# Where the values are subtracted in a delta-rule recurrence: on TensorE with minus the identity, or on VectorE

**Trace summary.** The page is one execution under the profiler, slowest core; times in us unless marked ns, Lnnn a source line. Parts: engine busy times, 40 slices in busy tenths (PEclk is TensorE's granted clock), DMA queues, the critical chain, the costliest instruction groups (busy, mean ns, idle before and its releaser), DMA issues.

```text
span 750.0 us, 32897 instructions; the slowest of 8 cores (740.4 to 750.0 us)
## 1 busy us (share of the span) xinstructions
PE 581.5 (78%) x14459; PEld 400.7 (53%) x14459; DVE 588.2 (78%) x1294; ACT 301.2 (40%) x741; POOL 358.0 (48%) x467
## 2 busy tenths in 40 slices
PE   1469349969996899889968996989698978589455
PEld 0345227657764775467536753676467644465122
DVE  2677995798889889998799888979797859833673
ACT  2356205433534372436333732464335533323232
POOL 3023431442563567355755676456755574522342
PEclk9978667856888899999979998999899998669786
DMA  6500000010001000000200001000100010001001
GB/s 196 185 1 2 29 0 3 32 59 4 3 3 59 3 4 5 30 4 4 59 30 3 5 33 56 3 4 5 57 3 4 3 58 4 3 3 60 29 28 56
DMA packets 10461, 21.29 MB, mean 28 GB/s; under 512 B 976, under 2 KB 976, under 8 KB 10320
## 3 DMA queue, kind: packets, MB, share of 16 engines
q1 hardware_dynamic: 10320, 19.20, 7.9%
HBM read 15.01 MB, written 4.19 MB: 26 GB/s over the span
## 4 chain that ended last, share of the span: by engine, by line
DVE 46%; PE 24%; issue 12%; POOL 11%; ACT 5%; DMA 1%; POOLq 0%; SPq 0%; DVEq 0%; ACTq 0%
DVE inv L1090 12%; DVE outer L1086 11%; DVE acc L999 7%; PE bank L496 4%; PE bank L497 3%; PE bank L498 3%; PE bank L607 2%; PE chain_ps L543 2%; DVE inv L1070 2%; PE bank L531 2%; PE bank L589 2%; DVE inv_t L1096 2%; POOL neg_b_gram L1350 1%; DVE w_part L951 1%; POOL v_tok L356 1%
## 5 line engine op out<-in xcount | busy, mean ns | idle before, releaser
L999 DVE SCALAR_TENSOR_TENSOR acc<-raw,params,acc 128x256 f32<-128x256 f32 x288 | 146.1, 562 | 19.3 <-ACT acc L708 19.3
L1090 DVE TENSOR_TENSOR inv<-inv,outer 128x30 f32<-128x30 f32 (+14 forms) x240 | 103.5, 431 | 7.6
L1086 DVE TENSOR_TENSOR outer<-inv 128x30 f32<-128x30 f32 (+14 forms) x240 | 88.6, 369 | 6.8
L607 PE MATMUL bank<-w_f,late_rows 128*128 128x512 f32 x128 | 72.0, 698 | 9.4 <-ACT gate L733 8.9
L589 PE MATMUL bank<-w_o,o_gated 128*128 128x512 f32 x128 | 65.2, 636 | 10.4 <-issue 10.4
L743 ACT ACTIVATE u_sb<-chain_ps 128x128 f32<-128x128 f32 x64 | 17.9, 280 | 120.3 <-PE chain_ps L543 120.1
L531 PE MATMUL bank<-kq 32*32 32x64 f32 x2048 | 57.8, 226 | 7.4 <-issue 7.3
L1364 POOL TENSOR_TENSOR o_rstd<-o_var,minus_half 128x16 f32<-128x16 f32 x16 | 48.3, 3033 | 28.4 <-DVE o_var L1112 28.4
L739 ACT ACTIVATE rhs<-chain_ps 128x128 f32<-128x128 f32 x64 | 17.8, 279 | 93.3 <-PE chain_ps L543 93.2
L531 PEld LDWEIGHTS bank<-kq 32*32 32x32 f32 x2048 | 36.4, 107 | 31.8 <-issue 31.3
L543 PE MATMUL chain_ps<-rhs,inv_t 32*32 32x32 f32 x2048 | 32.0, 202 | 25.4 <-DVE inv_t L1101 20.1
(11 more groups left out here) (178 smaller groups left out, 1660.6 us busy)
## 6 DMA issues: line engine op xcount, KB each, us to landing
x_in<-in_x_dram SPq DMA_DIRECT2D x8, 512.0 KB, 3.9
late_rows<-in_x_dram SPq DMA_DIRECT2D x7, 512.0 KB, 4.8
out_dram<-late_rows SPq DMA_DIRECT2D x12, 256.0 KB, 2.2
late_rows<-in_L_attn_Wk_dram SPq DMA_DIRECT2D x4, 256.0 KB, 5.6
late_rows<-in_L_attn_Wq_dram SPq DMA_DIRECT2D x4, 256.0 KB, 7.7
late_rows<-in_L_attn_Wv_dram SPq DMA_DIRECT2D x4, 256.0 KB, 8.4
late_rows<-in_L_attn_Wg_dram SPq DMA_DIRECT2D x4, 256.0 KB, 8.7
z_q<-in_L_ffn_weight_dram SPq DMA_DIRECT2D x2, 512.0 KB, 6.6
```

The lines of the kernel that those rows point to most:

```text
L607: last = pe.matmul(b[:], x_dt[:, kc, P * n:P * n + P], w_f[:, kc], start=(kc == 0), stop=(kc == Q4 - 1))
L999: dve.scalar_tensor_tensor(a[:, m], r[:, m, j:j + G], conv_w[:, t, 2 * half + m, j:j + 1], a[:, m], ALU.mult, ALU.add).then_inc(conv_made. ...
L1086: dve.tensor_tensor(o, inv[:, j + 1:, j:j + 1].broadcast_to([P, n, j]), inv[:, j:j + 1, 0:j].broadcast_to([P, n, j]), ALU.mult).then_inc(s ...
L1090: dve.tensor_tensor(inv[:, j + 1:, 0:j], inv[:, j + 1:, 0:j], o, ALU.add).then_inc(s.sem, 1)
```

**Starting point.**

- median of 3 runs: 748.89 us
- profiled execution: its time, its span: 751.83 us, 750.0 us
- VectorE (DVE) busy: 588.2 us, 78%
- TensorE (PE) busy: 581.5 us, 78%
- GpSimd (POOL) busy: 358.0 us, 48%
- ScalarE (ACT) busy: 301.2 us, 40%
- copies z to rhs by ScalarE: 64 in 17.8 us, 279 ns each
- idle time of ScalarE before them: 93.3 us

**Reference program.**

```python
# x: (8, 2048, 512); 16 heads of 32; q, k, v: causal conv of 4 taps, silu, norm
def step(S, qkvb):
    q_t, k_t, v_t, b_t = qkvb
    err = (v_t - einsum('bhk,bhkv->bhv', k_t, S)) * b_t
    S = S + einsum('bhk,bhv->bhkv', k_t, err)
    o_t = einsum('bhk,bhkv->bhv', q_t, S)
    return (S, o_t)
...
x = x + layernorm(attn(layernorm(x)))      # attn: the scan, RMS norm, gate, Wo
x = x + layernorm(ffn(layernorm(x)))       # ffn: rows and weights quantised in blocks of 32
```

**Change tried.** In the groups 0 to 6, VectorE makes rhs as z_ps minus the values, at the start of slots 0, 3, 6, ... of its body; the product with minus the identity and ScalarE's copy are gone there. The last group is as before.

```diff
+        def apart_from_kv(g):
+
+            return g < groups - 1
+
...
-                pe.matmul(z_ps, minus_ident[:], kv_tok[p][:, :, c], start=True, stop=False, skip_group_check=True)
+                if not apart_from_kv(g):
+                    pe.matmul(z_ps, minus_ident[:], kv_tok[p][:, :, c], start=True, stop=False, skip_group_check=True)
...
-                tiles(z_ps, lambda r, q: key[r, 0, q, C * c:C * c + C], lambda r, q: st[r, q], first=False).then_inc(z_full.sem, 1)
+                tiles(z_ps, lambda r, q: key[r, 0, q, C * c:C * c + C], lambda r, q: st[r, q], first=apart_from_kv(g)).then_inc(z_full.sem, 1)
...
                     for n, step in enumerate((move_z, move_u, move_state)):
-                        if rec:
+                        if rec and n:
                             step(g1, c)
...
+            def subtract_values(g, c):
+                if c == 0:
+                    dve.wait_ge(kscale_made.sem, kscale_made.after(g, 2))
+                dve.wait_ge(z_full.sem, z_full.after(g, c + 1))
+                dve.tensor_tensor(rhs[:], z_ps.rearrange("p (q v) -> p q v", q=Q4), kv_tok[parity(g)][:, :, c], ALU.subtract)\
+                   .then_inc(rhs_made.sem, 1)
...
                 for n in range(3 * NC):
+                    if rec and n % 3 == 0:
+                        subtract_values(g1, n // 3)
                     beside = ()
```

**Estimate beforehand.** VectorE was taken to bound the kernel where the change acts, with 46% of the chain that ended last. Work 1.7 plus order 1.5 minus 0.7 returned gave 2.5 us in each of 7 bodies, 17 us: 766 us, range 755 to 775.

**After the run.** New time over old: 1.0292, so slower.

The changed kernel takes 771.43 us (median of 4 runs, from 769.27 us) against 748.94 us before: 1.0292 times as long, 95% interval 1.0268 to 1.0317, or 22.5 us more. One of the four runs, at 787.89 us, was in a slower state, with one die at a lower granted clock; the ratio leaves it out, and the other three have a median of 771.0 us, 22.1 us above the time before. The profiled execution took 771.86 us; its span is 770.0 us.

The account below looks back on a forecast made before the run.

Parts of the forecast that it names:

- the moved work costs 1.7 us in each body: Per body on VectorE: chunk 3's subtraction hides in the wait for GpSimd's gram, the other seven cost about 1.7 us.
- an estimate of 0.25: One VectorE subtraction of 128 elements out of PSUM: about 0.25 us, estimated from 0.42 us for one of 256.
- seven of the eight subtractions stand where VectorE is full: All but chunk 3's subtraction stand in stretches where VectorE is full or feeds what others wait for: about 1.7 us.
- VectorE stops at chunk 1 and turns beta 1.5 us later: Slot 3: row sums and convolution now stand behind z of chunk 1; beta's turn comes about 1.5 us later per body.
- the late z of chunk 4 counts nothing: VectorE reaches chunk 4's z some 8 us late, after the transpose; convolution held the state copy back anyway: nothing counted.
- no other chunk stops VectorE: VectorE's queue: only chunk 1 was called bad and priced, at 1.5 us per body; no stop elsewhere was counted.
- ScalarE's shorter queue gives 0.7 us back in each body: ScalarE's shorter queue and TensorE's missing products may together return about 0.7 us in each of 7 bodies.
- The rival, an end near 743 us from ScalarE's earlier taps: ScalarE reaches the next projection's taps 0.9 us earlier per body, subtractions fall into VectorE's idle time; chance of faster 0.08.

**Why the prediction held in its range, and which of its steps missed.**

**The main cause.** The change ties VectorE's queue to the recurrence: in 56 places VectorE must now wait until TensorE has made z (keys times state). VectorE runs its instructions in order, and a subtraction at its head whose z isn't there holds back everything behind it. With VectorE only waiting for z, in the same 56 places, and no work moved at all, the kernel took 768.90 us, 20.5 us more than before; the change itself costs some 22 us (771.43 us). With the subtractions kept only where VectorE hardly stops for z (chunks 0, 2, 4 and 7, that of chunk 4 placed ahead of VectorE's wait for GpSimd) it took 750.58 us, which can't be told from the time before. A reading of this, which no run tests by itself, is that VectorE and TensorE used to slip past each other within a body, each ahead in another stretch, and that now each stretch takes as long as the slower of the two. The chain that ended last fits it: TensorE 24% and VectorE 46% before, 42% and 35% after; with the waits alone 41% and 34%; with 56 spare subtractions that wait for nothing 20% and 49%.

The Trainium skill, "TensorE: Matmul & The Clock Gate", section "Architectural detail: the array is 16× 32×32, not 1× 128×128", says of ScalarE and VectorE that they are "strict FIFO". The trace agrees: in every body of the changed kernel from the second on, the row sums start only behind the subtraction of chunk 1, although their input had been there for 4 to 6 us (in one body ready at 426.5 us, read at 431.09).

**That the moved work costs 1.7 us in each body (12 us in all): wrong.** This was the largest term of the sum. The price of one was right: 0.28 us from start to end, with the next starting 0.21 us after it, against an estimate of 0.25. But 56 spare subtractions in the same places, which waited for nothing, made the kernel only 1.8 us longer (750.19 us). The step that failed is that seven of the eight subtractions stand where VectorE is full. That holds only for the elimination half of the body, where 28 spare subtractions cost 4.2 us, 0.15 us each. In the first half VectorE has idle time before convolution (19.3 us over the run), quantisation (11.7 us), beta (11.0 us) and GpSimd's gram (21.2 us), and extra work slides into it. A 46% share of the chain doesn't say that each microsecond added to the engine is one added to the end.

**That VectorE stops at chunk 1 and turns beta 1.5 us later: right in kind, near in size.** In a body read in both traces beta is turned 14.29 us after the inverse instead of 12.04, so 2.25 us later. The kernel before, with only a wait for z of chunk 1 on VectorE, took 756.51 us, 7.9 us more, which is 1.1 us for each body against 1.5 predicted. With chunk 1 given back to TensorE and ScalarE in the changed kernel it took 768.51 us, and only 2 to 3 us came back, within the noise; stops at chunk 5 grew.

**That the late z of chunk 4 counts nothing: wrong.** The delay itself was right, 8 us from z to its subtraction. The reasoning looked at the state copy, which was late anyway, and not at TensorE's queue: the output and gate products of the next slots used to run while VectorE waited for GpSimd, and now stand behind the late rhs, ahead of z of chunk 5. TensorE is idle for 6.24 us there, and the first products behind it run at half speed. Moving that one subtraction ahead of VectorE's wait for GpSimd made the kernel 3.4 to 4.6 us shorter (766.85 us).

**That no other chunk stops VectorE: missed.** The forecast priced one stop. The changed kernel has 6.6 us of stops at chunk 3 and 7.0 us at chunk 5 besides. With a wait at chunk 1 alone the kernel before took 7.9 us more, with all 56 waits 20.5 us more: the waits beyond chunk 1, and what one stop does to the next, are the larger part, and the forecast had nothing for them.

**That ScalarE's shorter queue gives 0.7 us back in each body: not shown.** No run took ScalarE's copy away by itself. The rival, an end near 743 us from ScalarE's earlier taps, didn't come about: ScalarE does sit idle longer (215.3 us for u, 120.3 before), but because u, the product behind rhs, comes later.

So 766 us stood 5 us under the measured 771.4, inside the range of 755 to 775, and that it came so near is luck: it had 12 us for the work, which cost 1.8, and 10.5 us for the waits, which cost 20.5, and these two errors cancel; what is left of the difference is the 5 us that ScalarE and TensorE were to give back. What stays open: how the 12.6 us or so that the waits beyond chunk 1 cost divide over chunks 3, 5 and 6. They don't add up one by one, since each stop moves the next, and the changed kernel (35.4 us of stops, late chunk 4) and the kernel with waits alone (40.0 us of stops, chunk 4 in time) reach nearly the same time by different mixtures.

**What to carry to other kernels.**

When a step of a recurrence is moved to another engine, its own duration matters less than the place in that engine's queue: look up, for each place, when the input arrives and when the engine gets there. If the engine is first, all its later work pays; if it is late, ask what the producer has queued behind the answer. Where the spare work is cheap and the waits are dear, move only those steps at which the new engine arrives second, or put the step ahead of an existing wait: half of the subtractions, placed so, gave 750.58 us against 748.58, a cost of at most 3.4 us by the interval. Price the waits by themselves as well as the work: here the waits alone cost 20.5 us and the work alone 1.8 us.

**What the runs showed of the hardware.**

TensorE's granted clock fell where the late rhs of chunk 4 left it idle. By stretch (us, busy time and count of PE, PEld, DVE, ACT, POOL, granted clock, DMA share, GB/s), after, around the 6.24 us of idle time that end at 469.33 us:

```profile
461.00:463.00 2.00, 2.00 (x25) 0.75 (x12) 0.00 (x0) 0.00 (x0) 2.00 (x3) 1.00 0.29 105
463.00:466.00 3.00, 0.10 (x1) 0.00 (x0) 0.00 (x0) 0.00 (x0) 3.00 (x5) 0.90 0.57 193
466.00:469.30 3.30, 0.00 (x0) 0.00 (x0) 2.85 (x6) 0.00 (x0) 2.42 (x8) 0.50 0.00 0
469.30:472.00 2.70, 2.21 (x97) 2.05 (x98) 2.70 (x9) 0.37 (x2) 2.70 (x2) 0.50 0.02 6
472.00:475.30 3.30, 3.30 (x6) 1.15 (x5) 2.96 (x11) 2.75 (x6) 3.09 (x1) 0.50 0.00 0
475.30:480.00 4.70, 4.54 (x88) 3.31 (x86) 2.91 (x9) 2.26 (x4) 0.00 (x0) 0.96 0.37 115
```

1.00 is the 2.4 GHz level and 0.50 the 1.2 GHz level; 0.90 and 0.96 are stretches that hold both. Behind the idle time four rows of output products took 3.78 us; the four ahead of it took 1.98 us, and the same two times stand in the traces of cores 4, 5 and 6 in this body. So part of a wait is paid twice, as the products behind it run at half speed. The Trainium skill, "TensorE: Matmul & The Clock Gate", section "What's actually happening", describes a gate that halves the clock after idleness and opens with activity; these rows agree.

The stretch from chunk 1 to the masked gram, which has the first part of that idle time in it, and the elimination half behind it, before and then after:

```profile
421.00:453.00 32.00, 30.04 (x898) 19.45 (x897) 25.62 (x54) 15.05 (x39) 21.68 (x26) 1.00 0.12 37
453.00:486.50 33.50, 27.13 (x657) 18.62 (x655) 31.65 (x75) 12.84 (x31) 17.93 (x21) 0.90 0.06 18
```

```profile
431.00:466.30 35.30, 29.24 (x844) 18.59 (x832) 27.99 (x67) 15.26 (x37) 24.10 (x24) 0.94 0.10 33
466.30:502.50 36.20, 30.59 (x740) 20.16 (x741) 32.78 (x79) 12.54 (x28) 18.54 (x22) 0.82 0.05 17
```

The 0.82 is of core 2; the other seven cores had 0.86 to 0.91 in that half. How much of the 22 us the clock is wasn't isolated. The early subtraction of chunk 4, which took away this idle time and its slow products together, gave back 3.4 to 4.6 us.

The subtraction of 128 elements per partition with one operand in PSUM took 284 ns in the median, and an element-wise product of 256 took 413 ns on average with one operand in PSUM and 425 ns with both in SBUF. The Trainium skill, "VectorE: DVE Perf Modes", in its section on the TRN2 errata, has (N + 151) / 0.96 ns for a 32-bit tensor_tensor, from which 291 ns and 424 ns are estimated: the trace is within 3% of them.
